# A decoder layer on one core: for the second group of sequences, the statistics of the first norm are issued in the same step as the residual

## The diff under test

`Q_STEP(1)` becomes 19 instead of 20, as the last group already has it relative to its `Y_STEP`. On VectorE the statistics of group 1 move from the midst of step 20 to the end of step 19, right behind the addition of the residual, and the normalisation from step 21 to step 20. The two transposes and the split into parts move from step 21 to step 20, the issue of the writes to DRAM likewise, and the issue of the reads back from step 22 to step 21. The place of the transposes' bank in the ring moves with them. The steps of the cross attention stay, and no instruction is added or removed.

```diff
@@ -51,7 +51,8 @@
 W_STEP = lambda w: 12 + 2 * w
 Y_STEP = lambda g: UG * g + UG - 1 + PV_LAG
 PJ_STEP = lambda p: UB * p + UB - 1 + PV_LAG
-Q_STEP = lambda g: Y_STEP(g) + (0 if g == NG - 1 else 1)
+AT_ONCE = (1, 3)
+Q_STEP = lambda g: Y_STEP(g) + (0 if g in AT_ONCE else 1)
 X_STEP = lambda g: Y_STEP(g) + (7,6,7,7)[g]
 SX_AT = (0, 0, 1, 2, 2, 3, 3, 4)
 ST_AT = lambda g: (5, 5, 6, 6, 7, 7, 8, 8) if g in (0, NG - 1) else (5, 5, 6, 6, 7, 8, 9, 9)
@@ -878,8 +879,8 @@
                     dve.wait_ge(s["tanh_done"], f + 1)
                     gated = SG[:, f % 2, :, :].rearrange("i c t -> i (c t)")
                     v.scalar_tensor_tensor(gated, gated, 1.0, g_bank(f)[:, :], ALU.add, ALU.mult).then_inc(s["gated"], 1)
-                for grp in range(NG - 1):
-                    if Y_STEP(grp) + 1 == n:
+                for grp in range(NG):
+                    if Y_STEP(grp) + 1 == n and grp not in AT_ONCE:
                         first_norm_stats(grp)
                 for grp in range(NG):
                     if Q_STEP(grp) + 1 == n:
@@ -971,7 +972,7 @@
                         bs = slice(GB * grp, GB * grp + GB)
                         v.tensor_tensor(Y[:, :, :], shared("pj", p)[:, 0:GB * D].rearrange("t (b d) -> t b d", b=GB),
                                         Y[:, :, :] if second else X[:, bs, :], ALU.add).then_inc(s["y_added"], 1)
-                        if p == 2 * NG - 1:
+                        if second and grp in AT_ONCE:
                             first_norm_stats(grp)
                 for b in range(B):
                     if X2_STEP(b) - 1 == n:
```

## What the kernel has to compute

```python
def _layernorm(x, axis=-1, eps=1e-05):
    m = jnp.mean(x, axis=axis, keepdims=True)
    v = jnp.var(x, axis=axis, keepdims=True)
    return (x - m) / jnp.sqrt(v + eps)
...
    x = _layernorm(x + _L0_attn_ref(x, L0_attn_ln_gamma, L0_attn_ln_beta, L0_attn_Wq, L0_attn_Wk, L0_attn_Wv, L0_attn_Wo), axis=-1)
    x = _layernorm(x + _L0_xattn_ref(ctx_2048, x, L0_xattn_b, itok_Bx1_68_817), axis=-1)
    x = _layernorm(x + _L0_ffn_ref(x, L0_ffn_router_w, L0_ffn_gate_w, L0_ffn_up_w, L0_ffn_down_w), axis=-1)
    return x
```

## Baseline

| | |
|---|---|
| time, median of 3 runs | 236.83 us (236.5 to 236.87) |
| the profiled execution's own time | 236.88 us |
| its span in the profile | 235.1 us |
| mean granted TensorE clock | 0.998 of full speed |
| TensorE matmul busy (PE) | 219.4 us, 93% |
| VectorE busy (DVE) | 180.5 us, 77% |
| ScalarE busy (ACT) | 134.6 us, 57% |
| GpSimd busy (POOL) | 108.7 us, 46% |
| chain that ended last, by engine | PE 62%, DVE 19%, DMA 5%, issue 4%, ACT 4%, SPq 2% |

### One profiled run, no edit

One profiled execution on the slowest core, in us unless ns is written; L12 is line 12 of the kernel. 1 busy time (PEld: TensorE's weight loads), 2 busy tenths in 40 slices (PEclk: granted clock), 3 DMA queues, 4 the chain that ended last, 5 costly groups with the idle time before them and its releaser, 6 DMA issues.

```text
span 235.1 us, 6468 instructions
## 1 busy us (share of the span) xinstructions
PE 219.4 (93%) x2360; PEld 204.3 (87%) x2360; DVE 180.5 (77%) x474; ACT 134.6 (57%) x465; POOL 108.7 (46%) x159
## 2 busy tenths in 40 slices
PE   7788899999999898999889999999999999999991
PEld 7688799989999798889679998999999899999991
DVE  2488788888777996668984898967999548959865
ACT  3478667576674757873566324476535664444540
POOL 2466688666954385333562023532243312522431
PEclk9999999999999999999999999999999999999999
DMA  5996030438450015021033040330000000000010
GB/s 139 327 412 287 3 102 3 116 80 244 123 191 3 0 37 169 7 81 26 2 103 105 1 107 0 108 102 3 0 4 24 5 3 0 24 3 0 0 28 22
DMA packets 18040, 17.61 MB, mean 75 GB/s; under 512 B 3310, under 2 KB 16120, under 8 KB 17336
## 3 DMA queue, kind: packets, MB, share of 16 engines
q1 hardware_dynamic: 17144, 16.66, 23.3%
q10 hardware_dynamic: 864, 0.53, 0.9%
HBM read 11.69 MB, written 5.25 MB: 72 GB/s over the span
## 4 chain that ended last, share of the span: by engine, by line
PE 62%; DVE 19%; DMA 5%; issue 4%; ACT 4%; SPq 2%; POOL 1%; POOLq 0%; DVEq 0%; ACTq 0%
PE bank L1289 10%; PE bank L1044 7%; PE bank L1045 6%; PE bank L1046 6%; PE bank L1050 6%; PE bank L1094 5%; PE bank L1120 5%; PE bank L1133 4%; DVE NMX L854 3%; ACT EX L658 3%; PE bank L1189 3%; DVE NMX L832 2%; PE bank L1263 2%; PE bank L1075 2%; PE bank L1177 2%
## 5 line engine op out<-in xcount | busy, mean ns | idle before, releaser
L658 ACT ACTIVATE EX<-bank,NMX 128x128 f32<-128x128 f32 x128 | 46.0, 372 | 34.6 <-DVE NMX L854 34.5
L523 POOL TENSOR_TENSOR EX<-EX,RCP 128x512 f32<-128x512 f32 x32 | 33.3, 1042 | 27.3 <-DVE RCP L961 27.0
L636 ACT ACTIVATE SG<-bank 128x512 f32<-128x512 f32 x32 | 19.1, 598 | 33.5 <-PE bank L1046 33.5
L1289 PE MATMUL bank<-WD,HT 128*128 128x128 f32 x256 | 34.7, 278 | 0.3 <-DVE HT L908 0.3
L880 DVE SCALAR_TENSOR_TENSOR SG<-SG,bank 128x512 f32<-128x512 f32 x32 | 21.9, 683 | 14.6 <-ACT SG L636 14.5
L1289 PEld LDWEIGHTS bank<-WD,HT 128*128 128x128 f32 x256 | 31.2, 192 | 1.0 <-issue 0.9
L534 POOL TENSOR_TENSOR Z<-WY,Z 128x256 f32<-128x256 f32 x26 | 19.0, 729 | 27.8 <-ACT WY L651 27.8
L915 DVE COPY PTs<-bank 128x512 f32<-128x512 f32 x32 | 22.0, 687 | 9.9 <-PE bank L1050 9.8
L658 ACT ACTIVATION_READ_ACCUMULATOR EX<-bank,NMX 128x1 f32 x128 | 26.9, 210 | 0.0
L832 DVE TENSOR_REDUCE NMX<-bank 128x4 f32<-128x512 f32 x32 | 21.8, 682 | 2.1 <-PE bank L1177 1.9
L854 DVE TENSOR_REDUCE NMX<-bank 128x4 f32<-128x512 f32 x32 | 21.3, 665 | 1.3 <-PE bank L1094 1.3
(11 more groups left out here) (167 smaller groups left out, 591.4 us busy)
## 6 DMA issues: line engine op xcount, KB each, us to landing
k_rows<-KT SPq DMA_DIRECT2D x12, 192.0 KB, 3.4
KP<-k_rows SPq DMA_DIRECT2D x4, 576.0 KB
q_rows<-QT SPq DMA_DIRECT2D x12, 192.0 KB, 2.4
QP<-q_rows SPq DMA_DIRECT2D x8, 288.0 KB
RAWG<-in_L_ffn_gate_w SPq DMA_DIRECT2D x1, 1024.0 KB, 9.7
RAWU<-in_L_ffn_up_w SPq DMA_DIRECT2D x1, 1024.0 KB, 11.7
WD<-in_L_ffn_down_w SPq DMA_DIRECT2D x1, 1024.0 KB, 11.1
WV<-in_L_attn_Wv SPq DMA_DIRECT2D x1, 512.0 KB, 7.1
```

Source lines behind the costliest of these rows:

```text
L523: g.tensor_tensor(e, e, RCP[:, n % 4, :, None].broadcast_to([P, HU, P]), ALU.mult).then_inc(s["p_norm"], 1)
L658: ins = a.activation(EX[:, n % 3, j * P:(j + 1) * P], bank[S_BANK[n % 3]][:, j * P:(j + 1) * P], ACT.Exp, bias=NMX[:, n % 4, j:j + 1], acc ...
L1289: ins = mm(to[:, h2 * D:(h2 + 1) * D], HT[:, f % 2, i, h2 * P:(h2 + 1) * P], WD[:, e, i, :], start=i == 0, stop=i == 1)
```

## On the chip

Run time went up by 0.64%.

The changed kernel took 237.73 us (median of 7, 237.6 to 239.06) against 236.5 us of the kernel before beside it (median of 7, 236.39 to 236.87). The ratio is 1.0064, with a 95% interval of 1.0053 to 1.0074: slower by about 0.6%. Two of the seven executions of the changed kernel, 239.06 and 238.76 us, had a mean granted clock of 0.987 (0.994 to 1.000 in the other five) and raise that ratio; the medians differ by 1.23 us, or 0.52%.

What follows compares the result with a forecast made beforehand. TensorE and VectorE were both taken to run nearly without gaps between 75 and 95 us. The terms -0.9 +0.5 +0.4 us sum to about nothing, so 236.8 us was predicted, range 235.8 to 238.0.

Steps and rivals of the forecast that it cites:

- removed wait: Before the second group's first cross attention scores: query rows return some 2 us sooner, removing TensorE's wait of 0.9 us.
- longer stand: At the two query transposes' new place: TensorE stands about 1.4 us for X1 instead of 0.92, losing about 0.5 us.
- VectorE's delay: Statistics, norm and query split precede the next unit's maximum, leaving less to fill waits for ScalarE: 0.1 to 0.7 us.
- case for slower: VectorE's delay holds up TensorE in full and the exponentials after it slip: 237.8 us; chance of slower 0.31.

## Afterwards

### Why the prediction was wrong

**The outcome.** The forecast was no change that matters, 236.8 us; measured were 237.73 us against 236.5 us, slower by 0.64% (0.53 to 0.74). The time lies inside the stated range of 235.8 to 238.0 us, but not where the sum put it: of its three terms, -0.9 us for a removed wait, +0.5 us for a longer stand of TensorE and +0.4 us for VectorE's delay, the first two came to nothing in the measured times, and the third was 1.09 us. The prediction's own case for slower, VectorE's delay holding up TensorE in full and the exponentials after it slipping, had 237.8 us, close to what was measured; slower had a chance of 0.31. That it comes so close is in part luck, since a collision of 0.45 us, told below, was in none of its terms.

**The main cause.** The change puts the statistics (0.9 us) and the norm (0.65 us) of the second group on VectorE ahead of maxima that ScalarE's next exponentials wait for, and it runs the statistics beside a GpSimd instruction of 1.28 us, until whose end the last of them stood. Three units (of four heads each) later, the maximum of the scores came 1.09 us late. Three runs split this. With the statistics alone moved and kept clear of GpSimd, the delay was 0.12 us and the time 236.8 us against 236.7: they hold up one maximum by 1.00 us, but no longer stand ahead of the next, which gets nearly all of it back. With the statistics alone moved as the change moves them, beside the GpSimd instruction, the delay was 0.57 us, so the collision is 0.45 us. With the norm alone moved it was 0.52 us, and 237.13 us against 236.7. Together 0.12 + 0.45 + 0.52 = 1.09 us. The changed kernel with that GpSimd instruction a step later fits this too: 0.62 us against 0.12 + 0.52. These delays come from one profiled execution of each kernel. In the medians of the timed executions the statistics with the collision cost 0.60 us and the norm 0.43 us, together 1.03 of the change's 1.23 us. In the ratios it is 0.27% + 0.15% = 0.42%, against 0.64% (0.52% by the medians), so 0.1 to 0.2% of the time is accounted for by the traces alone.

**Step that failed: the removed wait as a gain of 0.9 us.** The prediction booked in full, as 0.9 us, the 0.95 us that TensorE waited for the second group's query rows. The wait did go, but a second one stood behind it: the next query product needs a bank that ScalarE empties into VT. In the kernel before that was done at 94.17 us, only 0.37 us before the product started (94.54). With the rows brought early and nothing else changed, the product waited 0.59 us for VT instead, and the time was 236.65 us against 236.6, with a gain of at most 0.11% inside the interval. The wait was worth 0.3 us in one profiled execution and nothing measurable in the timed ones.

**Step that failed: TensorE's longer stand as a cost of 0.5 us.** That TensorE would come to the transposes near 77.3 us and stand there longer was right; it stood 2.04 us, not 1.4, mostly since the collision with GpSimd made the norm later (1.58 us with that GpSimd instruction moved). But it was no cost of its own. With the transposes fed from data that were there already, that wait fell away and the kernel still took 237.63 us against 236.6; with the transposes left in their old step it took 237.77 us. TensorE would have waited at another place: in the first of these two runs it stood 0.80 us for a bank that VectorE's late maximum had to read, and then 0.43 us for ScalarE's VT.

**Step that was mis-sized: VectorE's own delay of 0.1 to 0.7 us.** The mechanism was named rightly: statistics and norm stand ahead of the next maximum, and the norm had filled time in which VectorE waits for ScalarE, and no longer does. The two came to 0.12 + 0.52 = 0.64 us, within those bounds. What the prediction left out is the neighbour on the other engine, another 0.45 us. It took the statistics over at their old length of 0.88 us, without asking what GpSimd runs at the new place. There GpSimd subtracts a piece of the expert weights for 1.28 us, and the last small instruction of the statistics took 0.63 instead of 0.17 us, ending within 0.03 us of the end of GpSimd's. Moving that one GpSimd instruction brought the changed kernel to 237.25 us, and the delay from 1.09 to 0.62 us. The trace of the kernel before has the same picture already, in the norm of the first group:

```profile
51.23 1.03 POOL L523 TENSOR_TENSOR EX<-EX,RCP 128x512 f32<-128x512 f32 x1
...
51.63 1.01 DVE L889 TENSOR_SCALAR X<-Y,YMV,YRS 128x128 f32<-128x128 f32 x2
```

Two instructions that take 0.65 us together for the second group take 1.01 us here, beside a GpSimd instruction that ends at 52.26 us; they end at 52.64 us, one such instruction's time (0.38 us) behind it. The trace agrees with what the Trainium skill says in "SBUF — State Buffer", section "Who interferes with whom": VectorE in a 2-port mode, which `tensor_scalar` can enter, and GpSimd share a port pair, and whoever issues first holds it for the whole instruction while the other "fully blocks". That it is this port and not another common resource is the page's statement; the runs show only that the one instruction stands until the other ends.

**What remains open.** Why the timed executions of the kernel before gain nothing from early query rows, where its profiled execution gained 0.3 us, was not settled. It fits that the wait for the rows, 0.95 us there, was 0.7 us or less in five other kernels that fetch the rows in the same steps, and absent in one of them.

### What to carry to other kernels

Before work is moved ahead on a busy engine, look at what it passes: an instruction that fills a wait for another engine is free where it stands, and can cost most of its length ahead of the instruction that this other engine waits for (here 0.52 us for a norm of 0.65 us). Work that stood ahead of such an instruction anyway and moves ahead of an earlier one costs less, as the later one gets the time back (here 0.12 us for statistics of 0.9 us). Look also at what the engine beside it runs at the new place; here a `tensor_scalar` of 2 numbers per partition lost 0.46 us to a GpSimd instruction, and shifting that one a step earlier, into a gap of GpSimd's, made the early statistics all but free. And book a removed wait only down to the next wait behind it: look for the next buffer that the waiting engine needs, and when it came free.

### What the runs showed of the hardware

A stand of VectorE behind GpSimd is not shown as a wait. It appears as a longer instruction, with no releaser. In the changed kernel the last `tensor_scalar` of the statistics, YVE, measured 0.63 us against 0.17 in its three other places. Where the moved GpSimd instruction, WGl, ran from 80.76 to 82.02 us, the two norm instructions that start at 80.77 took 1.64 us together, against 0.64 us for the same two in the changed kernel. Not every VectorE instruction stood so. In the changed kernel the other statistics beside WGl (75.71 to 76.48 us, `bn_stats` and `bn_aggr`) took 0.49 and 0.25 us, against 0.48 and 0.25 in the kernel before without it. The maxima (`tensor_reduce` from a PSUM bank) that ran beside the same GpSimd instruction in the kernel before (75.93 us, beside WGl from 75.58 to 76.87) kept their 0.68 us.
